# Four more expert steps with a rounded down product, and one rounding moved ahead of a tanh

## The diff under test

`FINE` gets steps 5, 9, 13 and 22, so that nine of the 24 steps have their down product as three rounded products in place of one f32 product. For each added step ScalarE rounds the weights and the activations and GpSimd makes both remainders. In the last step, 23, ScalarE now rounds the activations of step 22 ahead of the tanh of step 23, not behind it.

```diff
-FINE = (15, 17, 19, 20, 21)
+FINE = (5, 9, 13, 15, 17, 19, 20, 21, 22)
 NF = 3
 SUMED = {4: 0, 9: 1, 15: 2}
 STATE = {5 + k + k // 4: k for k in range(DS)}
@@ ScalarE
             for s in range(STEPS):
                 c, j = divmod(s, CSTEPS)
+                if s == STEPS - 1 and s - 1 in FINE:
+                    act_round(s - 1)
                 tanh_gate(s)
-                if s - 1 in FINE:
+                if s < STEPS - 1 and s - 1 in FINE:
                     act_round(s - 1)
```

## The computation

```python
x = x + jnp.tanh(g_xattn[0]) * L0_xattn(ctx_1024, layernorm(x))   # Mamba-like scan, 16 states
x = x + jnp.tanh(g_ffn[0]) * L0_ffn(layernorm(x))                 # 64 experts, below
x = x + jnp.tanh(g_xattn[1]) * L1_xattn(ctx_1024, layernorm(x))   # second scan
x = x + jnp.tanh(g_ffn[1]) * L1_ffn(layernorm(x))                 # ternary weights, Hadamard

def L0_ffn(x):                       # H = 256, I = 96, E = 64, top 8
    combine = top8_softmax(x @ gate_weight.T)
    for wgu, wd, we in experts:
        gate, up = jnp.split(x @ wgu, 2, axis=-1)
        acc = acc + we[:, None] * ((silu(gate) * up) @ wd)
```

## The kernel as it stood

| | |
|---|---|
| time, median of 3 runs | 185.68 us (185.28 to 185.7) |
| time of the profiled execution | 185.75 us |
| its span, slowest core | 183.9 us (others 183.0 to 183.5) |
| PE busy | 173.4 us, 94% |
| DVE busy | 144.4 us, 78% |
| ACT busy | 130.8 us, 71% |
| POOL busy | 113.1 us, 62% |
| granted TensorE clock | 1.000 (0.999 on one core) |

### One profiled run, no edit

How to read it: one execution, slowest core, us unless ns; L and a number is a source line. 1 busy time by engine, 2 the same in 40 slices (tenths; PEclk the granted TensorE clock), 3 DMA queues, 4 the chain that set the end, 5 groups by cost and what they waited for, 6 DMA issues and landing times.

```text
span 183.9 us, 3372 instructions; the slowest of 8 cores (183.0 to 183.9 us)
## 1 busy us (share of the span) xinstructions
PE 173.4 (94%) x1169; PEld 153.7 (84%) x1169; DVE 144.4 (78%) x256; ACT 130.8 (71%) x258; POOL 113.1 (62%) x104
## 2 busy tenths in 40 slices
PE   4989898969999999999999999999999999999994
PEld 4865666638899999999999999999999999976682
DVE  0589999998575559999489894898868898576993
ACT  2789799889965966888748886956989954532532
POOL 2119789899329976585855858588989782411100
PEclk9999999999999999999999999999999999999999
DMA  6899992030467586249949999699222100000000
GB/s 158 253 308 340 341 361 80 2 114 23 90 208 282 201 247 175 94 45 283 157 115 315 358 176 290 66 312 350 58 61 57 57 4 0 2 0 4 2 0 29
DMA packets 10897, 27.66 MB, mean 150 GB/s; under 512 B 1496, under 2 KB 2680, under 8 KB 10496
## 3 DMA queue, kind: packets, MB, share of 16 engines
q1 hardware_dynamic: 10592, 26.35, 49.7%
q10 hardware_dynamic: 288, 1.10, 1.9%
HBM read 27.29 MB, written 0.16 MB: 149 GB/s over the span
## 4 chain that ended last, share of the span: by engine, by line
PE 80%; ACT 6%; DVE 6%; issue 2%; POOL 2%; DMA 2%; DVEq 0%
PE banks L871 24%; PE banks L891 22%; PE banks L869 12%; PE banks L710 5%; PE banks L760 3%; DVE hs L1103 3%; DMA pa<-in_pa 2%; PE banks L854 2%; ACT L471 1%; POOL dBu L354 1%; ACT banks L504 1%; PE banks L714 1%; PE banks L810 1%; PE banks L959 1%; PE banks L735 1%
## 5 line engine op out<-in xcount | busy, mean ns | idle before, releaser
L371 POOL TENSOR_TENSOR wlo<-rawgu,whi 128x512 fp32r<-128x512 f32 x48 | 61.3, 1305 | 15.2 <-ACT whi L493 15.2
L871 PE MATMUL banks<-xsp,whi 128*128 128x256 f32 x368 | 67.0, 283 | 0.0
L871 PEld LDWEIGHTS banks<-xsp,whi 128*128 128x128 f32 x368 | 57.2, 191 | 0.4
L869 PE MATMUL banks<-xsp,wlo 128*128 128x256 f32 x184 | 55.3, 300 | 0.0
L1103 DVE TENSOR_TENSOR_SCAN hs<-banks,dBu 128x512 f32<-128x512 f32 x32 | 38.8, 1216 | 1.5
L891 PE MATMUL banks<-rawd,work 128*128 128x256 f32 x152 | 35.8, 379 | 0.0
L869 PEld LDWEIGHTS banks<-xsp,wlo 128*128 128x128 f32 x184 | 35.1, 191 | 0.4
L606 ACT ACTIVATE work<-banks 128x512 f32<-128x512 f32 x24 | 14.3, 597 | 26.6 <-PE banks L871 24.9
L891 PEld LDWEIGHTS banks<-rawd,work 128*128 128x128 f32 x152 | 27.5, 190 | 3.0
L504 ACT ACTIVATE banks<-delta,Aneg 128x255 f32<-128x255 f32 x64 | 27.6, 466 | 2.8 <-DVE hs L1103 2.8
L1205 DVE SCALAR_TENSOR_TENSOR work<-work,banks 128x512 f32<-128x512 f32 x24 | 16.4, 684 | 16.3 <-ACT work L606 16.2
(11 more groups left out here) (207 smaller groups left out, 252.4 us busy)
## 6 DMA issues: line engine op xcount, KB each, us to landing
rawgu<-in_experts SPq DMA_DIRECT2D x24, 512.0 KB, 9.2
rawd<-in_experts SPq DMA_DIRECT2D x24, 256.0 KB, 8.4
stage<-in_wffn SPq DMA_DIRECT2D x2, 1024.0 KB, 15.3
B0s<-rows_b SPq DMA_DIRECT2D x4, 256.0 KB, 5.9
stage<-in_wffn ACTq DMA_DIRECT2D x1, 1024.0 KB, 13.7
taps<-in_taps SPq DMA_DIRECT2D x1, 640.0 KB, 6.4
cz<-rows_c SPq DMA_DIRECT2D x4, 128.0 KB, 8.0
hs<-rows_b SPq DMA_DIRECT2D x2, 256.0 KB, 7.8
```

The costliest lines, as they stand in the source:

```text
L371: pool.tensor_tensor(wlo[:, s % NSP, z], rawgu[:, s % NGU, z], whi[:, s % NSP, z].bitcast(F32), ALU.subtract).then_inc(sm("lo_done"), 1)
L869: pe.matmul(to, l4[:, k, g, f], xsp[:, k, 0], start=(k == 0), stop=False)
L871: ins = pe.matmul(to, h4[:, k, g, f], xsp[:, k, i], start=False, stop=(i == 1 and k == KD - 1))
```

## Forecast, written ahead of the run

The prediction took TensorE, gapless from step 5 to the end of the expert steps, as the bound. Savings of 1.16 us less a 0.9 us wait at step 22 gave -0.25 us, so 185.4 us, between 184.9 and 185.9.

## On the chip

The edit hardly moved the run time (+0.28%).

| | before | after |
|---|---|---|
| time, median of 16 runs each | 185.78 us | 186.22 us |
| ratio after to before | | 1.0028, 95% interval 1.0016 to 1.0040 |
| PE busy (share of span) | 173.4 us (94%) | 172.4 us (94%) |
| ACT busy | 130.8 us | 135.1 us |
| POOL busy | 113.1 us | 123.0 us |

The kernel became slower by 0.3%, about 0.5 us. TensorE has 1 us less to do and still ends later. (The medians differ by 0.44 us; the ratio of 1.0028 is 0.52 us.)

A forecast was written before the change was run, and what follows sets the result against it.

The forecast's parts named there:

- What a product saves: TensorE's down products in the expert steps: 1.73 us plain against 1.44 us rounded, so four more remove 1.16 us.
- No wait from steps 5, 9 and 13: ScalarE and GpSimd, idle in most steps and preparing four steps ahead, cause no wait; the tail starts 0.87 us sooner.
- the forecast sum: Whole kernel: four savings of -1.16 us plus a wait of 0.9 us at down 22 give -0.25 us.
- Step 22's remainder comes late by GpSimd's order: GpSimd's tail: the remainder follows the last sum of y, ends at about 158.7 us; TensorE wants it at 157.79.
- Its size: TensorE's wait ahead of the down product of step 22, put at about 0.9 us.
- The place of the rounding on ScalarE doesn't matter: Step 23: rounding step 22's activations before the last tanh neither helps nor hurts, as the remainder waits for GpSimd's order.
- The slow side: ScalarE or VectorE behind around steps 13 to 15, three steps save nothing: 186.3 us; slower by over 0.3% had 0.08.

## Looking back

### Why the prediction was wrong

The change turned four f32 down products into rounded ones and made the kernel slower by 0.28% (0.16 to 0.40%), 185.78 to 186.22 us; the prediction was 185.4 us, between 184.9 and 185.9, and a time within 0.3% as the likeliest outcome, which 0.28% just still is. The main cause is that the saving of four cheaper products, 1.15 us in all, was outweighed by two waits of TensorE for work that stood in the wrong order on other engines: 1.21 us for the remainder of step 22's activations on GpSimd, and 0.52 us for a sum of absolute weights on ScalarE. With only these two orders changed, all four rounded products kept, the kernel took 184.88 us, a ratio of 0.9942 (0.9925 to 0.9959) to the kernel before. "Stretch" below is the time from the first gate and up matmul to VectorE's add of the finished expert sum: 111.34 us before the change, 111.97 us after it.

- **What a product saves: right.** The prediction read 1.73 us for the plain one and 1.44 us for the rounded one and took four times the difference off. (The "eight f32 matmuls" are eight records in the trace; the kernel issues four.) With both waits removed the stretch was 110.23 us, 1.11 us less than before.
- **No wait from steps 5, 9 and 13: wrong, and this is the step that failed.** The prediction put the wait at nothing, because ScalarE and GpSimd idle in most steps and prepare the gate and up weights four steps ahead. But what ScalarE makes has more than one consumer, each with a lead of its own. The sum of absolute weights in step 14 is used by TensorE in the very next step, and before the change it ended at 118.96 us, 0.05 us before TensorE used it. The rounding of step 13's activations, 0.52 us, went in front of it, and TensorE lost 0.52 us, more than the 0.29 us that step 13 saves. With that rounding put behind the sum the wait was gone; done on top of the other reordering, this took the stretch from 110.76 to 110.23 us. (Alone the edit gained nothing, 186.52 us, since the wait in the tail grew by 0.5 us.) Of the 0.88 us between the forecast sum, -0.25 us, and the stretch's +0.63 us, this step is 0.52 us, and the undersized wait below is 0.31. With this step put right and all else as forecast, the sum would have come to about 185.9 us, the upper end of the range.
- **Step 22's remainder comes late by GpSimd's order: right.** The prediction named the sum of y ahead of it, fed by a VectorE product, as the reason for TensorE's wait at step 22's down product. With the remainder made ahead of that sum the time was 185.10 us (ratio 0.9963, 0.9942 to 0.9984). With step 22 as the only added step it was 187.06 us (ratio 1.0070, 1.0052 to 1.0088): the stretch grew by 0.93 us, which is a wait of 1.21 us less a saving of 0.29 us, whatever the other three do.
- **Its size: too small, by 0.3 us.** Forecast 0.9 us, the idle time was 0.99 us, and the loss from start to start 1.21 us. Three things were left out. The forecast let TensorE begin the down product of step 20 at 155.78 us, by the chain; the timeline before the change has it begin at 155.62, 0.16 us sooner. It took the remainder's end for TensorE's start; after the change the remainder ends at 158.69 us and the matmul starts at 158.84. And that first matmul then holds up the second by 0.07 us. Small differences the other way take 0.07 us off again. The timeline's line for the first of the three (start us, us):

```profile
155.62 0.28 PE L891 MATMUL banks<-dhi,ahi 128*128 128x256 f32 x1
```

- **The place of the rounding on ScalarE doesn't matter: right.** With it put back behind the tanh the stretch was 111.97 us as with the change.
- **The slow side: the right place, the right number by luck.** The prediction gave 186.3 us for the case that ScalarE falls behind around steps 13 to 15 and the earlier steps save nothing, with a chance of 0.08 for anything slower by over 0.3%. The place is right. The number is close to the measured 186.22 us because two errors cancel: it gives up all of the 0.87 us that steps 5, 9 and 13 should have brought to the tail, where 0.52 us were lost, and it holds the same wait of 0.9 us, where 1.21 us were lost. The case was seen and not looked into; one look at what TensorE takes from ScalarE at step 15 would have shown a sum that ended 0.05 us before its use. The terms as measured, -1.15 + 0.52 + 1.21 = +0.58 us, are inside the interval of the measured time, +0.30 to +0.74 us.

### What to carry to other kernels

On an engine that works in order, idle time and a lead of several steps for the main stream say nothing about one added instruction: list every item behind it, and for each the engine that uses it and how long before its use it is done. An item whose result is used just as it ends passes added time on to the bottleneck, here 0.52 us of 0.52; put new work behind it, and put new work that the bottleneck will ask for ahead of items that wait for someone else. And count a wait from start to start of the bottleneck's instructions, not by the idle time alone.

### What the runs showed of the hardware

A VectorE product of 128x512 f32 elements with both inputs in SBUF took 0.69 us beside an idle GpSimd. Where it started during a GpSimd pass, its length depended on how far that pass had got. With step 13's rounding moved, alone or together with the other reordering, the product of step 21 began 0.11 to 0.21 us after the start of a 1.3 us pass and took 1.61 to 1.72 us, on all 16 cores of the two executions. With only step 22's remainder moved ahead, the last product began 0.95 us after the start of such a pass and took 0.91 us, on all eight cores. In each of these the product ended 0.54 to 0.56 us after the end of the pass. VectorE's instructions with one input in PSUM were not touched: after the change, all 176 element-wise products and sums of this size with one SBUF and one PSUM input that ran beside a GpSimd pass between 110 and 160 us took 0.69 us (eight cores together).

It shows as a longer instruction, not as a wait. In the Trainium skill, "SBUF — State Buffer" has the rule for it, in the section on who interferes with whom: such a pair shares a port pair under an exclusive lock. The traces agree in that only the product with two SBUF inputs is held up, and by more the more of the pass is left. That it ends 0.55 us after the pass, where it takes 0.69 us alone, they leave open. In the kernel with only the rounding of step 13 moved, this turned a gain of 0.52 us into none. The lock is read from the traces; no run was made for it alone.
